# Maxima and scores issued in pairs over both halves of the array, in an attention block with a routed feed-forward layer

## The chip, the cores and the metric

One core of one Trainium2 chip runs the whole program. The metric is the device time of one execution in microseconds (us), from three timed runs of the kernel before. TensorE is called PE below, VectorE DVE, ScalarE ACT, GpSimd POOL, and SyncE, which only issues transfers here, SP.

## The reference, cut to what matters

```python
x = x + attn(layernorm(x))      # x is (1, 2048, 512) float32
x = x + moe(layernorm(x))       # 8 experts, top 2

# attn: 32 heads of 16, 8 groups of keys and values (4 heads share one)
Q = (x @ Wq + bq); K = (x @ Wk + bk); V = (x @ Wv + bv)
scores = einsum('bhqd,bhkd->bhqk', Q, K) / sqrt(16)
out = einsum('bhqk,bhkd->bhqd', softmax(scores, axis=-1), V)
```

The softmax is over 2048 keys for each of 32 x 2048 rows of queries.

## The kernel before

The attention part is worked through in 32 **rounds** `i` (8 groups of keys times 4 chunks of 512 queries). A round has 16 **steps** `kt`, one for each tile of 128 keys. Softmax needs the largest score of each query row first, so the scores are computed twice:

- **Maxima.** A unit `m` of maxima is the product of 128 queries of one head with 1024 keys: two matmuls of 512 columns ("halves" `q` 0 and 1, `max_half`, line 724) into two neighbouring PSUM banks. DVE reduces the 1024 columns to one number per query (L1033). Units alternate between banks 2, 3 and banks 4, 5, so a unit waits until the unit two before it is reduced (`m_done`). There are 32 units for each round; they run one to two rounds ahead of the scores (`maximum_of`).
- **Shift.** When all maxima of a round stand, DVE combines them (L1038), PE transposes them (`max_transpose`, L734), DVE turns them into two rows of negated maxima (`make_shift`, L1047 and L1050), and SP copies these rows into the queries' array `q_st`.
- **Scores.** `score_unit` `u` (L752), four in a step, one per head, multiplies 128 keys by 512 queries. Its contraction also takes in the rows of the shift and rows of ones, so the maximum is already subtracted. ACT applies the exponential (L594).
- **Value product.** `value_product` (L758) multiplies the four tiles of probabilities of the *previous* step by the values. It is eight matmul records on the full array.

Keys and queries are held twice, in partitions 0 to 49 and in partitions 64 to 113 (`HALVES`). A contraction has 16 rows for each of three terms (high part times high part, low times high, high times low) and two rows for shift and ones. Before, **scores use only the lower half** of the array's rows **and maxima only the upper half**.

Score results go round a **ring of three PSUM banks** (`SBANKS`). `RING` lists the 64 scores of a round in order, with two more entries: `outputs` (the transpose of the round's finished outputs, L770) and `maxima` (the transpose L734). An entry waits until the entry three before it has left its bank: a score by ACT's exponential (`p_ready`), `outputs` by DVE's `normalise` (L1057, L1059, semaphore `onorm_ready`), `maxima` by DVE's second half of the shift (`neg_ready`). Every engine works strictly in its written order:

```python
score_unit(i, REP * kt)
if with_max:
    max_half(j, m, 0)
```

At the turn of a round, ACT copies the outputs of the finished round out of PSUM (`copy_outputs`, L584) between its third and its fourth exponential, and this copy waits for the last value product of that round.

Ahead of round 0 there is an **opening stretch**: 46 units of maxima (all 32 of round 0 and 14 of round 1) are mixed with the last 34 of the projection matmuls (L697, two records each).

## Time and profile before

| what | value |
|---|---|
| median of three runs | 1979.53 us (1977.21 to 1979.68) |
| profiled execution | 1979.22 us |
| its span, first to last instruction | 1977.6 us |
| opening stretch, 95.8 to 214.1 us | 118.3 us |
| rounds, 214.1 to 1633 us | 1419 us |
| PE busy share, DVE, ACT | 91%, 72%, 61% |

A busy PE is not a PE at its peak: matmuls overlap, and their ends are modelled. What counts is the distance from the start of one to the start of the next, and what the start waited for. The 1.6 us between the span and the execution's time lie outside the program's own instructions.

### The profile page before, as it was taken

The page shows a single profiled execution, that of the slowest core. Times are in us where ns is not written, and L with a number is a line of the kernel's source. Part 1 is how long each engine was busy: PE and PEld are TensorE (multiplying, and loading weights), DVE is VectorE, ACT ScalarE, POOL GpSimd, SP SyncE. Part 2 cuts the span into 40 slices and gives each one's busy share as a digit, 9 for nine tenths or more (in the row PEclk, how much of TensorE's full clock was granted, in tenths as well). Part 3 has the DMA queues.
Part 4 walks back from the last instruction along what each step waited for, and adds up shares of the span by engine and source line. Part 5 has one row for each costly group of instructions (what it writes and reads, how often), then busy time and mean ns, then how long its engine had stood idle before and what let it go on. Part 6 is the DMA issues. An engine that isn't in the chain of part 4 may idle for free.

```text
span 1977.6 us, 29858 instructions
## 1 busy us (share of the span) xinstructions
PE 1794.1 (91%) x9850; PEld 757.7 (38%) x9851; DVE 1425.9 (72%) x1503; ACT 1204.8 (61%) x2291; POOL 176.4 (9%) x181
## 2 busy tenths in 40 slices
PE   5899999999999999999999999999999998957980
PEld 3533333333333333333333333333333336615870
DVE  4244688888888888888888888888888705562214
ACT  2210577777777777777777777777777773322330
POOL 4310111000000000000000000000000005051006
PEclk9955799999999999999999999999999999977995
DMA  5421633231131113112111111121110004034548
GB/s 185 94 65 34 136 110 110 50 70 22 20 57 20 20 20 57 27 28 50 29 20 20 41 20 20 28 48 23 20 41 4 26 3 152 1 125 157 165 138 255
DMA packets 74072, 123.95 MB, mean 63 GB/s; under 512 B 26600, under 2 KB 29176, under 8 KB 73216
## 3 DMA queue, kind: packets, MB, share of 16 engines
q1 hardware_dynamic: 59616, 79.85, 17.4%
q0 software_dynamic: 11920, 40.93, 6.3%
q10 hardware_dynamic: 2448, 1.84, 0.4%
q8 instruction: 74, 1.21, 0.3%
q14 instruction: 14, 0.11, 0.0%
HBM read 74.22 MB, written 47.84 MB: 62 GB/s over the span
## 4 chain that ended last, share of the span: by engine, by line
PE 83%; DVE 6%; issue 4%; POOL 3%; ACT 2%; DMA 1%; ACTq 0%; SPq 0%; DVEq 0%; POOLq 0%
PE bank L724 29%; PE bank L758 25%; PE bank L752 12%; PE bank L849 7%; PE bank L697 5%; DVE max_kc L1033 4%; POOL slots_x L378 1%; PE bank L770 1%; PE bank L925 1%; POOL xs L387 1%; POOL ys L387 1%; ACT arena_p L594 1%; PE bank L876 1%; PE bank L712 1%; DVE shift L1050 0%
## 5 line engine op out<-in xcount | busy, mean ns | idle before, releaser
L1033 DVE TENSOR_REDUCE max_kc<-bank 128x1 f32<-128x1024 f32 x1024 | 1210.2, 1220 | 235.1 <-PE bank L724 231.0
L594 ACT ACTIVATE arena_p<-bank 128x512 f32<-128x512 f32 x2048 | 1061.5, 601 | 337.0 <-PE bank L752 337.0
L752 PE MATMUL bank<-q_st,k_st 50*128 50x512 f32 x2048 | 788.7, 464 | 44.5 <-DVE shift L1050 38.1
L724 PE MATMUL bank<-k_st,q_st 50*128 50x512 f32 x2048 | 701.6, 454 | 12.2 <-DVE max_kc L1033 8.0
L758 PE MATMUL bank<-arena_p,v_cur 128*32 128x512 f32 x4096 | 553.2, 612 | 0.7 <-ACT arena_p L594 0.7
L724 PEld LDWEIGHTS bank<-k_st,q_st 50*128 50x128 f32 x2048 | 323.4, 192 | 556.5 <-DVE max_kc L1033 515.2
L752 PEld LDWEIGHTS bank<-q_st,k_st 50*128 50x128 f32 x2048 | 339.5, 186 | 239.0 <-ACT arena_p L594 169.1
L758 PEld LDWEIGHTS bank<-arena_p,v_cur 128*32 128x32 f32 x4096 | 80.9, 108 | 132.6 <-ACT arena_p L594 72.2
L697 PE MATMUL bank<-xT,arena_p 128*128 128x512 f32 x160 | 113.5, 842 | 2.8 <-ACT xT L545 2.8
L1173 DVE TENSOR_TENSOR x2T_lo<-bank,x2T_hi 128x512 fp32r<-128x512 f32 x39 | 27.0, 692 | 104.1 <-ACT x2T_hi L600 104.1
L324 POOL COPY v_cur<-v_all 128x256 f32 (+1 forms) x8 | 3.2, 400 | 1105.7 <-PE bank L758 1105.7
L554 ACT ACTIVATE qf<-bank,bq_sb 128x512 f32<-128x512 f32 x16 | 11.0, 687 | 129.5 <-PE bank L697 129.5
L654 ACT ACTIVATE ys<-bank 128x512 f32<-128x512 f32 x39 | 23.4, 599 | 84.4 <-PE bank L849 84.4
L1057 DVE RECIPROCAL o_rec<-bank 128x16 f32<-128x16 f32 x33 | 8.5, 258 | 65.0 <-PE bank L770 65.0
L697 PEld LDWEIGHTS bank<-xT,arena_p 128*128 128x128 f32 x160 | 34.9, 247 | 45.9 <-issue 40.5
L849 PE MATMUL bank<-we_hi,x2T_hi 128*128 x156 | 46.5, 421 | 0.1
L849 PE MATMUL bank<-we_hi,x2T_lo 128*128 x156 | 42.9, 397 | 0.0
L849 PE MATMUL bank<-we_lo,x2T_hi 128*128 x156 | 42.0, 391 | 0.0
L378 POOL DMA_INDIRECT slots_x<-xn,slot_i x32 | 35.1, 1098 | 75.7 <-DVE slot_i L1216 63.6
L338 POOL TENSOR_TENSOR parts<-qf,parts 128x512 fp32r<-128x512 f32 x20 | 25.3, 1266 | 163.6 <-ACT parts L556 163.5
L1262 DVE SCALAR_TENSOR_TENSOR x_all<-xs,g_w,x_all 128x512 f32<-128x512 f32 x16 | 12.0, 751 | 31.2 <-DMA ys<-slots_y,slot_i 31.2
L925 PE MATMUL bank<-ident,xs 128*128 128x128 f32 x156 | 24.3, 280 | 10.1 <-DMA xs<-slots_x 9.8
(149 smaller groups left out, 817.3 us busy)
## 6 DMA issues: line engine op xcount, KB each, us to landing
q_st<-q_parts SPq DMA_DIRECT2D x192, 128.0 KB, 4.8
slots_x<-be_sb POOLq DMA_DIRECT2D x39, 256.0 KB, 2.3
xs<-slots_x SPq DMA_DIRECT2D x39, 256.0 KB, 2.7
slots_y<-ys SPq DMA_DIRECT2D x39, 256.0 KB, 2.0
q_parts<-parts SPq DMA_DIRECT2D x16, 512.0 KB, 2.9
we_raw<-in_L_ffn_expert_w POOLq DMA_DIRECT2D x8, 1024.0 KB, 8.0
k_st<-k_parts SPq DMA_DIRECT2D x48, 128.0 KB, 4.7
heads_out<-o_norm SPq DMA_DIRECT2D x33, 128.0 KB, 2.3
```

Of the source, the lines that this page charges most:

```text
L338: pool.tensor_tensor(parts[:, u, 1, :], qf[:, u, :], parts[:, u, 0, :].bitcast(F32), ALU.subtract).then_inc(parts_ready, 1)
L378: pool.indirect_dma_start(slots_x, bass.IndirectOffsetOnAxis(ap=slot_i[:, a, n:n + 1], axis=0), xn2[:, n % SR, :], None).then_inc(sc_dma[n ...
L387: pool.indirect_dma_start(buf[:, n % SR, :], None, slots_y, bass.IndirectOffsetOnAxis(ap=slot_i[:, a, n:n + 1], axis=0)).then_inc(yt_dma[n ...
L594: act.activation(probs[:, u % PRING, :], bank[:, ring_bank(("score", u)), :], ACT.Exp, scale=SCALE).then_inc(p_ready, 1)
L697: mm = pe.matmul(bank[:, PROJ_BANK[p], :], w, xT[:, c, k, :], start=(k == 0), stop=(k == KD - 1))
L724: return pe.matmul(bank[:, 2 + 2 * (m % 2) + q, :], q_st[64:64 + ROWS, j % SLOTS, h, qt * P:(qt + 1) * P], k_st[64:64 + ROWS, j // NC % KS ...
L752: pe.matmul(bank[:, ring_bank(("score", u)), :], k_st[0:ROWS, i // NC % KSLOTS, kt * P:(kt + 1) * P], q_st[0:ROWS, i % SLOTS, h, :], start ...
L758: mm = pe.matmul(bank[32 * h:32 * h + 32, 6, :], v_cur[:, kt, :], probs[:, (REP * kt + h) % PRING, :], start=(kt == 0), stop=(kt == NKT - 1))
L849: mm = pe.matmul(out_, a(k), w(k), start=(q == 0 and k == 0), stop=(q == 2 and k == KD - 1))
L925: mm = pe.transpose(bank[:, 5 + b, k * P:(k + 1) * P], src[:, k * P:(k + 1) * P], ident[:, :])
L1033: dve.reduce_max(max_kc[:, m:m + 1], bank[:, 2 + 2 * (m % 2):4 + 2 * (m % 2), :].rearrange("p a s -> p (a s)"), AX.X).then_inc(m_done, 1)
L1173: dve.tensor_tensor(x2T_lo[:, b, :, :], bank[:, 5 + b, :].rearrange("p (k s) -> p k s", k=KD), x2T_hi[:, b, :, :], ALU.subtract).then_inc( ...
```

## The change

PE's order in a step becomes: two scores, two units of maxima, two scores, value product. The two scores of a pair take different halves of the array's rows, and so do the two halves of a unit of maxima. The shift rows are therefore needed in both halves (four transfers instead of two), the ones are placed by transfers instead of memsets, and a maximum contracts 48 rows instead of 50. In the ring `outputs` and `maxima` move one score later. DVE does `normalise` after its first reduction of step 3 instead of step 2, and both halves of the shift after the first reduction of step 11 instead of after the first and the second of step 10. The same code of the maxima serves the opening stretch.

```diff
-    ONE = 2 * DK
-    THIRD = ONE + 2
-    ROWS = THIRD + DK
+    CROW = 3 * DK
+    ROWS = CROW + 2
...
-    RING.insert(REP * 2 + 3, ("outputs", 0))
-    RING.insert(REP * MAX_T + 4, ("maxima", 0))
+    RING.insert(REP * 3, ("outputs", 0))
+    RING.insert(REP * (MAX_T + 1) + 1, ("maxima", 0))
...
-            pool.memset(k_st[ONE:THIRD, :, :].bitcast(F32), 1.0).then_inc(ones_ready, 1)
-            pool.memset(k_st[64 + ONE:64 + THIRD, :, :].bitcast(F32), 0.0).then_inc(ones_ready, 1)
-            pool.wait_ge(ones_ready, 2)
+            for r in HALVES:
+                for slot in range(KSLOTS):
+                    pool.dma_start(k_st[r + CROW:r + ROWS, slot, :].rearrange("p (r s) -> p r s", s=P).bitcast(F32),
+                                   ones[0:2, :].unsqueeze(1).to_broadcast([2, T // P, P])).then_inc(ones_ready, 16)
...
-                    pool.memset(q_st[64 + ONE:64 + THIRD, :, :, :].bitcast(F32), 0.0).then_inc(ones_ready, 1)
...
-                for a in range(2):
-                    dst = q_st[ONE + a:ONE + a + 1, j % SLOTS, :, :].bitcast(F32)
-                    sp.dma_start(dst.rearrange("o h (t q) -> o (h t) q", t=TT),
-                                 shift[:, a, :].bitcast(F32)).then_inc(shift_dma, 16)
+                for r in HALVES:
+                    for a in range(2):
+                        dst = q_st[r + CROW + a:r + CROW + a + 1, j % SLOTS, :, :].bitcast(F32)
+                        sp.dma_start(dst.rearrange("o h (t q) -> o (h t) q", t=TT),
+                                     shift[:, a, :].bitcast(F32)).then_inc(shift_dma, 16)
...
-                return pe.matmul(bank[:, 2 + 2 * (m % 2) + q, :], q_st[64:64 + ROWS, j % SLOTS, h, qt * P:(qt + 1) * P],
-                                 k_st[64:64 + ROWS, j // NC % KSLOTS, (2 * half + q) * CH:(2 * half + q + 1) * CH],
+                r = HALVES[q]
+                return pe.matmul(bank[:, 2 + 2 * (m % 2) + q, :], q_st[r:r + CROW, j % SLOTS, h, qt * P:(qt + 1) * P],
+                                 k_st[r:r + CROW, j // NC % KSLOTS, (2 * half + q) * CH:(2 * half + q + 1) * CH],
...
-                pe.matmul(bank[:, ring_bank(("score", u)), :], k_st[0:ROWS, i // NC % KSLOTS, kt * P:(kt + 1) * P],
-                          q_st[0:ROWS, i % SLOTS, h, :], start=True, stop=True).then_inc(s_full, 1)
+                r = HALVES[h % 2]
+                pe.matmul(bank[:, ring_bank(("score", u)), :], k_st[r:r + ROWS, i // NC % KSLOTS, kt * P:(kt + 1) * P],
+                          q_st[r:r + ROWS, i % SLOTS, h, :], start=True, stop=True).then_inc(s_full, 1)
...
                 score_unit(i, REP * kt)
-                if with_max:
-                    max_half(j, m, 0)
                 score_unit(i, REP * kt + 1)
                 if with_max:
-                    max_half(j, m, 1).then_inc(m_full, 1)
+                    max_unit(j, m)
+                    max_unit(j, m + 1)
                 score_unit(i, REP * kt + 2)
+                score_unit(i, REP * kt + 3)
...
-                if with_max:
-                    max_half(j, m + 1, 0)
-                score_unit(i, REP * kt + 3)
-                if with_max:
-                    max_half(j, m + 1, 1).then_inc(m_full, 1)
...
-                        if kt == 2 and half == 0:
+                        if kt == 3 and half == 0:
                             normalise(i)
-
-                        part = 2 * (kt - MAX_T) + half
-                        if 0 <= part < 2 and not last:
-                            make_shift(i + 1, part)
+                        if kt == MAX_T + 1 and half == 0 and not last:
+                            make_shift(i + 1, 0)
+                            make_shift(i + 1, 1)
```

On PE, this is what stands around the transpose of the outputs (L770, step 2 to step 3) in the first round before. L724 is a half of maxima, L752 a score, L758 the value product.

```order
L752 MATMUL bank<-q_st,k_st 128x512
L758 MATMUL bank<-arena_p,v_cur 32x512 x4
L770 MATMUL bank<-ident,o_acc 128x128 x4
L724 MATMUL bank<-k_st,q_st 128x512
L752 MATMUL bank<-q_st,k_st 128x512
L724 MATMUL bank<-k_st,q_st 128x512
L752 MATMUL bank<-q_st,k_st 128x512
```

The same place after the change, where the lines are numbered a little lower (L749 score, L720 maxima, L755 value product, L767 transpose):

```order
L749 MATMUL bank<-q_st,k_st 128x512 x2
L720 MATMUL bank<-k_st,q_st 128x512 x4
L749 MATMUL bank<-q_st,k_st 128x512 x2
L755 MATMUL bank<-arena_p,v_cur 32x512 x4
L767 MATMUL bank<-ident,o_acc 128x128 x4
L749 MATMUL bank<-q_st,k_st 128x512 x2
L720 MATMUL bank<-k_st,q_st 128x512 x4
```

Before, the last score of step 2 and the second unit of maxima of step 2 follow the transpose; after, everything of step 2 is ahead of it, and what follows belongs to step 3.

On DVE, this is the round before the last, which is written out without a loop, before the change. L1033 is a reduction of one unit, L1057 and L1059 are `normalise`, L1038 combines, L1047 and L1050 make the shift.

```order
L1033 TENSOR_REDUCE max_kc<-bank 128x1 x5
L1057 RECIPROCAL o_rec<-bank 128x16
L1059 TENSOR_TENSOR o_norm<-bank,o_rec 128x256
L1033 TENSOR_REDUCE max_kc<-bank 128x1 x13
L1038 TENSOR_REDUCE max_q<-max_kc 128x16
```

And after it (L1025 is the reduction, L1049 and L1051 `normalise`, L1030 combines):

```order
L1025 TENSOR_REDUCE max_kc<-bank 128x1 x7
L1049 RECIPROCAL o_rec<-bank 128x16
L1051 TENSOR_TENSOR o_norm<-bank,o_rec 128x256
L1025 TENSOR_REDUCE max_kc<-bank 128x1 x11
L1030 TENSOR_REDUCE max_q<-max_kc 128x16
```

`normalise` now stands behind seven reductions of its round instead of five. The seventh is the first one of step 3, whose matmuls PE issues only after the transpose.

## Rows read from the trace of the kernel before

**Rows 1.** The page: span, the chain that ended last by engine, and DVE's costliest group

```profile
span 1977.6 us, 29858 instructions
...
PE 83%; DVE 6%; issue 4%; POOL 3%; ACT 2%; DMA 1%; ACTq 0%; SPq 0%; DVEq 0%; POOLq 0%
...
L1033 DVE TENSOR_REDUCE max_kc<-bank 128x1 f32<-128x1024 f32 x1024 | 1210.2, 1220 | 235.1 <-PE bank L724 231.0
```

**Rows 2.** The timeline (start, length, engine) of one regular step, PE and its weight loads

```profile
1003.84 0.50 PE L752 MATMUL bank<-q_st,k_st 50*128 50x512 f32 x1
...
1005.03 0.18 PEld L752 LDWEIGHTS bank<-q_st,k_st 50*128 50x128 f32 x1 [0.43 <-ACT arena_p L594]
...
1005.46 1.06 PE L758 MATMUL bank<-arena_p,v_cur 128*32 128x512 f32 x8
...
1006.46 0.50 PE L752 MATMUL bank<-q_st,k_st 50*128 50x512 f32 x1
```

**Rows 3.** The timeline of DVE in the same step

```profile
1004.60 2.35 DVE L1033 TENSOR_REDUCE max_kc<-bank 128x1 f32<-128x1024 f32 x2 [0.63 <-PE bank L724]
```

**Rows 4.** The timeline behind the transpose of the outputs, step 3

```profile
978.78 0.50 PE L752 MATMUL bank<-q_st,k_st 50*128 50x512 f32 x1
978.99 0.26 DVE L1057 RECIPROCAL o_rec<-bank 128x16 f32<-128x16 f32 x1 [0.29 <-PE bank L770]
979.28 0.42 DVE L1059 TENSOR_TENSOR o_norm<-bank,o_rec 128x256 f32<-128x256 f32 x1
...
979.76 0.50 PE L752 MATMUL bank<-q_st,k_st 50*128 50x512 f32 x1
...
980.41 1.06 PE L758 MATMUL bank<-arena_p,v_cur 128*32 128x512 f32 x8
```

**Rows 5.** The timeline behind the transpose of the maxima

```profile
999.96 0.49 PE L752 MATMUL bank<-q_st,k_st 50*128 50x512 f32 x1
...
1001.86 0.27 DVE L1050 SCALAR_TENSOR_TENSOR shift<-bank,shift 16x128 fp32r<-16x128 f32 x1
1002.16 1.15 SPq L438 DMA_DIRECT2D q_st<-shift  x2
...
1002.84 1.07 PE L758 MATMUL bank<-arena_p,v_cur 128*32 128x512 f32 x8
```

**Rows 6.** The timeline at a round's turn, step 1: exponentials behind the copy

```profile
973.50 2.06 ACT L594 ACTIVATE arena_p<-bank 128x512 f32<-128x512 f32 x4
...
974.57 1.06 PE L758 MATMUL bank<-arena_p,v_cur 128*32 128x512 f32 x8
```

**Rows 7.** Windows of two rounds: length, busy us (count) by engine, PEclk, DMA

```profile
955.70:999.75 44.05, 42.49 (x265) 15.47 (x262) 38.92 (x38) 33.66 (x65) 0.00 (x0) 1.00 0.13 22
...
1043.80:1089.20 45.40, 43.83 (x265) 15.86 (x261) 38.91 (x38) 33.66 (x65) 0.00 (x0) 0.96 0.11 21
```

**Rows 8.** The transposes of maxima by source line, and the second in the timeline

```profile
L734 PE MATMUL bank<-ident,max_q x32: 276/277/380, 180.3 to 1576.5; 128*16 128x128 f32 x32
...
245.70 0.28 PE L734 MATMUL bank<-ident,max_q 128*16 128x128 f32 x1
```

**Rows 9.** Windows around the opening stretch, columns as in rows 7 with PEld second

```profile
97.00:213.00 116.00, 116.00 (x159) 40.79 (x158) 55.78 (x49) 13.81 (x19) 10.52 (x9) 0.50 0.22 62
...
220.60:223.90 3.30, 3.30 (x16) 1.24 (x14) 2.35 (x2) 2.10 (x4) 0.54 (x1) 0.50 0.83 197
224.00:227.00 3.00, 2.97 (x24) 1.43 (x20) 2.03 (x4) 1.73 (x4) 0.00 (x0) 1.00 0.89 152
```

**Rows 10.** The timeline of the opening stretch on PE

```profile
95.80 2.04 PE L724 MATMUL bank<-k_st,q_st 50*128 50x512 f32 x4 [4.09 <-DMA q_st<-q_parts]
...
99.77 1.22 PE L724 MATMUL bank<-k_st,q_st 50*128 50x512 f32 x2
...
100.92 2.07 PE L697 MATMUL bank<-xT,arena_p 128*128 128x512 f32 x2
...
102.92 2.07 PE L724 MATMUL bank<-k_st,q_st 50*128 50x512 f32 x4
```

More of the change, by code:

```diff
@@ L326, in _ @@
             for p, (c, u) in enumerate(PROJ):
-                if p == EARLY:
-                    pool.wait_ge(xn_ready, NKT)
-                    pool.wait_ge(parts_ready, p)
-                    pool.memset(q_st[64 + ONE:64 + THIRD, :, :, :].bitcast(F32), 0.0).then_inc(ones_ready, 1)
-                    pool.wait_ge(ones_ready, 3)
                 if p == EARLY + 4:
@@ L420, in load_keys @@
                 for r in HALVES:
-                    for row, a in ((0, 0), (DK, 0), (THIRD, 1)):
+                    for row, a in ((0, 0), (DK, 0), (2 * DK, 1)):
                         sp.dma_start(k_st[r + row:r + row + DK, g % KSLOTS, :].bitcast(F32), src[a]).then_inc(done, 16)
@@ L428, in load_queries @@
                 for r in HALVES:
-                    for a in range(2):
-                        sp.dma_start(q_st[r + a * DK:r + (a + 1) * DK, slot, :, :].bitcast(F32), src[a]).then_inc(q_dma, 16)
-                    sp.dma_start(q_st[r + THIRD:r + ROWS, slot, :, :].bitcast(F32), src[0]).then_inc(q_dma, 16)
+                    for row, a in ((0, 0), (DK, 1), (2 * DK, 0)):
+                        sp.dma_start(q_st[r + row:r + row + DK, slot, :, :].bitcast(F32), src[a]).then_inc(q_dma, 16)
                 sp.wait_ge(q_dma, 16 * NQD * (j + 1))
@@ L435, in place_shift @@
                 sp.wait_ge(neg_ready, 1 + j + 1)
-                for a in range(2):
-                    dst = q_st[ONE + a:ONE + a + 1, j % SLOTS, :, :].bitcast(F32)
-                    sp.dma_start(dst.rearrange("o h (t q) -> o (h t) q", t=TT),
-                                 shift[:, a, :].bitcast(F32)).then_inc(shift_dma, 16)
-                sp.wait_ge(shift_dma, 1 + 32 * (j + 1))
+                for r in HALVES:
[3 more added lines that the diff above has]
+                                     shift[:, a, :].bitcast(F32)).then_inc(shift_dma, 16)
+                sp.wait_ge(shift_dma, 1 + 64 * (j + 1))
             def store_heads(i):
@@ L779, in _ @@
             pe.wait_ge(k0_dma, 16 * NKD)
-            pe.wait_ge(ones_ready, 3)
+            pe.wait_ge(ones_ready, 16 * KSLOTS * len(HALVES))
             pe.wait_ge(q_dma, 16 * NQD)
@@ L804, in attention_step @@
                 if kt == 0:
-                    pe.wait_ge(shift_dma, 1 + 32 * (i + 1))
+                    pe.wait_ge(shift_dma, 1 + 64 * (i + 1))
                 if kt == SPLIT and with_max:
@@ L1045, in make_shift @@
                     dve.wait_ge(mT_full, j + 1)
-                    dve.wait_ge(shift_dma, 1 + 32 * j)
+                    dve.wait_ge(shift_dma, 1 + 64 * j)
                     dve.tensor_scalar(shift[:, 0, :], maxima, -1.0, None, ALU.mult).then_inc(step_m, 1)
```

## The prediction, made before the changed kernel was run

> **What bounds the kernel now.** I read the page first. PE carries 83% of the chain that ended last, and DVE's reductions are busy 1210 of 1978 us and wait for PE for most of the rest [rows 1]. So the question is what sets PE's pace in a step. The timeline of one regular step shows it [rows 2]. The step's pace is 2.62 us from one score (1003.84) to the same place of the next step (1006.46), and the bare work is not what fills it. The score at 1005.03 had to wait until ACT had emptied the ring's bank of the score at 1003.84, three entries earlier: 1.19 us. The value product follows 0.43 later, and the next step 1.00 after that. 1.19 + 0.43 + 1.00 = 2.62. DVE needs 2.35 for its two reductions [rows 3] and idles the rest.
>
> Three places in a round are longer, and they are where the change acts: the outputs' transpose, the maxima's transpose, and the copy at the round's turn. A usual round takes 44.05 us; one in which the granted clock dipped takes 45.40 [rows 7]. Between the transpose at 245.7 and the last at 1576.5 lie 30 rounds and 1330.8 us [rows 8]; (1330.8 - 30 x 44.05) / 1.35 gives 7 dips. The opening stretch ran at half the clock throughout: 0.50 with PE busy 116 of 116 us [rows 9].
>
> **The regular step does not get shorter.** In the new order scores 0 and 1 leave together, then two units of maxima, then scores 2 and 3. Score 3 takes the bank of score 0, again three entries back, again 1.19 us after it; then 0.43 and 1.00. The loop is the same 2.62 us, with maxima of the same count inside it. The price is 0 for some 500 steps, covered by ACT's return of a bank. If that cover were gone, the step would fall to DVE's two reductions.
>
> **Outputs' transpose, +1.46 us a round.** The ring entry three behind `outputs` waits for `normalise`. Before, `normalise` ran right away (978.99), because DVE had done its reduction before the transpose: the value product came 980.41 - 978.78 = 1.63 after the first score [rows 4]. After, DVE must first reduce the first unit of step 3, which PE issues behind the transpose. From the step's first score: the unit whose last half has PE's second slot can be reduced after 1004.60 - 1003.84 = 0.76 [rows 2, 3]; the reduction takes 1.13 (2.35 for two, 1.22 for one [rows 1, 3]); `normalise` 979.70 - 978.99 = 0.71; the handover to PE 0.06 (979.76); then 0.43 to the value product. That makes 3.09 against 1.63. Score 2, and score 3 and the value product behind it, stand in PE's queue meanwhile. It happens in 31 rounds (the last has no maxima): 45 us.
>
> **Maxima's transpose, +0.06 a round.** Before, 1002.84 - 999.96 = 2.88 from score to value product [rows 5]. After: 0.76 + 1.13 + two shift halves of 0.27 + 0.03 between them + 0.06 + 0.43 = 2.95. 31 rounds: 2 us.
>
> **The round's turn, +0.49 a round.** ACT's copy of the outputs holds up its fourth exponential; before, the next step's third score waited for just that one, which cost under 0.1 us. After, it is score 3 of step 1 that waits, for the exponential of score 0, one place further in ACT's queue. Exponentials follow each other every (2.06 - 0.60) / 3 = 0.49 (four in 2.06, one in 0.60), so the value product at 974.57 comes 0.49 later [rows 6]. 31 rounds: 15 us. Together the rounds grow by 62 us.
>
> **The opening stretch, about -57 us.** Before, both halves of a unit use the same rows of the array and run one after the other. A block of two matmuls lasts 1.22, one of four 2.07 [rows 10], so a further matmul costs 0.43. Side by side, a unit saves 0.43: 46 x 0.43 = 20 us, and 118 becomes 98, if the clock stays. The clock is the larger question. It was down through 116 us of unbroken work, in which 2.00 of 3.15 us (100.92 to 102.92, after 99.77 to 100.92) were projections on all rows and the rest on half of the rows [rows 9, 10]. It came back right after 220.60 to 223.90, where pairs filled both halves and value products the whole array, at the same busy share of 1 [rows 9]. So the same busy share went once with 0.50 for 116 us and once with a rise; what differed is that both halves worked. After the change both halves work in the opening stretch too: projections for 2.00 of 2.72 us, a full pair for most of the rest. I therefore take it that the clock rises there as it did in the rounds, some 10 us after their first score at 214.1, so from about 106 us on; that is an inference from two stretches, hence a rival below. Then PE's 98 us halve to 49, and DVE's floor is 46 x 1.13 = 52. As units come in lumps and one engine waits for the other at times I take 56, plus 5 lost in the 10 us before the rise: 61, so -57. The bound with the clock down all the way is -20.
>
> The Trainium skill, page "TensorE: Matmul & The Clock Gate", Part 1, says the clock depends on how busy PE has recently been. The trace disagrees for 97 to 213, busy throughout at 0.50. By busy time alone the new order gives no reason for a rise, and the stretch would save 20 us instead of 57: the first rival.
>
> **Clock dips in the rounds, +32 us.** A dip cost 1.35 us and came in 7 of 30 rounds; the windows show it in the round from 1043.80, whose transpose is followed by the shift's stall [rows 7, 8]. After the change there are two such stalls a round, the new one with PE idle about as long. At the same odds there would be 14 dips in all (+10 us), with one at every stall 62 (+74). The two stalls lie 8 steps apart and the new one is preceded by the short transposes, so I go above equal odds: half of all, 31, so 24 more, 24 x 1.35 = 32.
>
> **Small edits at 0.** Two shift transfers more: SP issued two in 1.15 us at 1002.16 [rows 5], now four in 2.3, needed at the next round's start, five steps of 2.62 later; without that cover +1.2 a round. Next on SP are loads of queries that are needed a round or more later. On POOL memsets become eight transfers early on, and the later memset goes; PE's first maxima wait 4.09 us for the queries' own transfer, at 95.80 [rows 10], so neither is waited for. Contracting 48 rows instead of 50 changes no streamed column: the columns per matmul stay 512. The last 23 steps have no maxima but the same 2.62 loop: 0.
>
> **Sum.** 1977.6 + 62 - 57 + 32 = 2014.6, and 1.6 outside the span: 2016. The profiled execution (1979.2) is within 0.4 us of the median.
>
> **Rivals.**
> - *Clock stays down in the opening stretch* (22%). For it: half the clock held through 116 us of unbroken work. Against: the rise behind 220.60 to 223.90 [rows 9]. Time 2016 + 37 = 2053. The Trainium skill, page "TensorE: Matmul & The Clock Gate", leads to the same.
> - *The regular step falls to DVE's pace* (faster than before; 10%). If a ring bank came back within about 0.8 us of score 0, or score 3's wait lay in time that is idle anyway, the step would be bound by DVE: 2.35 instead of 2.62, 0.27 x 480 = -130 us, about 1885. It decides where that wait ends; against it stands the 1.19 from score to bank, which the new order does not touch [rows 2].
> - *Near cancellation* (7%): the stalls as computed and the clock up early (-57 + 62), but no dip more and the opening at its floor of 52: 1978 to 1985.
> - *Pairs of scores do not overlap* (the change doesn't do what it says; 3%): four further slots of 0.23 or so in a step, of which 0.5 us show: about 2270. Against: the doubling is seen only within one half [rows 10], and matmuls on different halves leave together in every step.
> - The forecast: 58%, 1984 to 2062 by itself, from no further dip to one at nearly every stall.
>
> **Numbers.** The range 1983 to 2062 leaves out the fast and the very slow case and a few per cent on each edge. 0.2% (4 us) is about what a measurement of this kernel tells from no change. Faster: 10% + 2% of the cancellation; same 5%; slower 83%.
>
> **What would show it.** In the changed profile: value products 2.62 apart in regular steps; behind the outputs' transpose the value product 3.1 after the first score, with PE waiting for `o_norm`; at the maxima's transpose 2.9 to 3.0; 0.5 more in step 1. Rounds of 46.1 without a dip and 47.4 with one. The opening stretch from 95.8 to about 156, PEclk 1.00 from about 104. I am wrong if the regular step leaves 2.62, if the clock stays 0.50 there, or if the dips number fewer than 14 or more than 50.

## The result, and the profile after

The changed kernel takes 2063.07 us (median of four runs, 2033.09 to 2075.42), the kernel before, run beside it, 1979.61 (1977.21 to 1980.9). The ratio is 1.0325, with a 95% interval of 1.0233 to 1.0417: slower. That ratio leaves out the two longest runs of the changed kernel, whereas its profile is of one of them (2072.01 us), so the ratio stands for about 2044 us and the sums below for 2070. What separates the four executions is mostly the clock: by their mean granted clocks (0.949, 0.935, 0.920 and 0.919) they spent some 207, 267, 331 and 336 us at half of it, an estimate (twice the missing share, times the span), for 2033, 2054, 2072 and 2075 us.

From the page of the kernel after (its span, and the shares of the chain that ended last) and from its groups of instructions by line, which answer to [rows 1]:

```profile
span 2070.4 us, 29923 instructions
PE 79%; issue 6%; ACT 5%; DVE 4%; POOL 3%; DMA 1%; ACTq 1%; SPq 0%; DVEq 0%; POOLq 0%
L1025 DVE TENSOR_REDUCE max_kc<-bank 128x1 f32<-128x1024 f32 x1024 | 1210.3, 1219 | 315.7 <-PE bank L720 309.9
L749 PE MATMUL bank<-q_st,k_st 50*128 50x512 f32 x2048 | 705.1, 501 | 129.6 <-DVE o_norm L1051 53.1 <-DVE shift L1042 47.9 <-ACT arena_p L589 16.8
```

PE's share of the chain fell from 83% to 79%. DVE's reductions are busy for the same 1210 us; they wait 316 us for PE instead of 235. The last row names the new idle time of PE: 53.1 us for `o_norm`, which the kernel before does not wait for in this way.

The span grew by 92.8 us. The transposes of the maxima (L730, before L734) cut it into three parts, as in [rows 8]:

```profile
L730 PE MATMUL bank<-ident,max_q x32: 276/277/278, 133.0 to 1643.1; 128*16 128x128 f32 x32
```

| part | before | after | difference |
|---|---|---|---|
| start, to the second transpose of a round (182.3) | 245.7 | 182.3 | -63.4 |
| 30 rounds, to the last transpose (1643.1) | 1330.8 | 1460.8 | +130.0 |
| last round and all behind it | 401.1 | 427.3 | +26.2 |

The windows of the kernel after: two rounds (one without a dip of the clock, one with), the opening stretch in two pieces, all 30 rounds, and the last round in two pieces. Columns: stretch, length, busy time (and instructions) of PE, PEld, DVE, ACT and POOL, granted clock, DMA share, GB/s.

```profile
663.60:710.60 47.00, 42.97 (x265) 15.55 (x261) 38.95 (x38) 33.75 (x66) 0.00 (x0) 1.00 0.12 21
710.60:758.80 48.20, 44.32 (x266) 16.14 (x262) 39.01 (x38) 33.82 (x66) 1.15 (x2) 0.96 0.33 58
91.00:96.00 5.00, 4.96 (x10) 1.82 (x10) 3.32 (x3) 0.00 (x0) 0.00 (x0) 0.50 0.85 315
96.00:149.00 53.00, 52.58 (x153) 17.48 (x151) 50.27 (x47) 13.82 (x19) 10.57 (x9) 1.00 0.33 80
182.30:1643.10 1460.80, 1342.19 (x7826) 487.00 (x7822) 1163.91 (x1107) 1014.35 (x1950) 29.02 (x52) 0.95 0.16 34
1640.00:1662.00 22.00, 17.72 (x101) 5.32 (x97) 0.56 (x2) 16.81 (x34) 0.00 (x0) 1.00 0.01 2
1663.00:1718.00 55.00, 50.85 (x163) 13.61 (x161) 2.88 (x3) 26.97 (x52) 0.00 (x0) 0.50 0.01 3
```

A round without a dip is 47.0 us, where [rows 7] has 44.05. The opening stretch ran at the full clock from 96.0 on and lasted 58.8 us (91.0 to 149.8) instead of 118.3. The last round fell to half the clock at 1662.8, which the kernel before did not.

**A regular step** after, from the timeline of all engines:

```profile
1193.79 0.50 PE L749 MATMUL bank<-q_st,k_st 50*128 50x512 f32 x2
1194.40 2.06 ACT L589 ACTIVATE arena_p<-bank 128x512 f32<-128x512 f32 x4 [0.63 <-PE bank L749]
1194.57 2.36 DVE L1025 TENSOR_REDUCE max_kc<-bank 128x1 f32<-128x1024 f32 x2
1195.05 0.18 PEld L749 LDWEIGHTS bank<-q_st,k_st 50*128 50x128 f32 x1 [0.47 <-ACT arena_p L589]
1195.47 1.07 PE L755 MATMUL bank<-arena_p,v_cur 128*32 128x512 f32 x8
1196.47 0.18 PEld L749 LDWEIGHTS bank<-q_st,k_st 50*128 50x128 f32 x2 [0.84 <-ACT arena_p L589]
```

Score 0 starts at 1193.79, its exponential 0.61 later. Score 3 gets the bank back at 1195.05, 1.26 after score 0, where [rows 2] has 1.19; then 0.42 and 1.00. The loop is 2.68 instead of 2.62.

**Behind the outputs' transpose** (L767) after, as against [rows 4]:

```profile
687.71 0.49 PE L749 MATMUL bank<-q_st,k_st 50*128 50x512 f32 x2
688.49 1.22 DVE L1025 TENSOR_REDUCE max_kc<-bank 128x1 f32<-128x1024 f32 x1 [0.91 <-PE bank L720]
689.63 0.25 DVE L1049 RECIPROCAL o_rec<-bank 128x16 f32<-128x16 f32 x1
689.91 0.42 DVE L1051 TENSOR_TENSOR o_norm<-bank,o_rec 128x256 f32<-128x256 f32 x1
690.39 0.50 PE L749 MATMUL bank<-q_st,k_st 50*128 50x512 f32 x2 [1.71 <-DVE o_norm L1051]
690.82 1.06 PE L755 MATMUL bank<-arena_p,v_cur 128*32 128x512 f32 x8
```

DVE reduces first (688.49) and normalises after it (689.63), while PE stands still for 1.71 us. From first score to value product it is 3.11 us.

Over all rounds, by medians, the distance between value products went from 2.62 to 2.69 in a regular step, from 3.22 to 4.70 in the one that holds the outputs' transpose, from 4.09 to 4.19 in the one behind the maxima's, and from 2.70 to 3.18 in step 1. The three places make 1.48 + 0.10 + 0.48 = 2.06 us a round; the other steps, 13 x 0.07, make the rest of the 2.93 by which a round without a dip grew. Thirty times 2.93 is 88 of the 130 us. The other 42 are the clock, in short stretches at half of it that are called dips here. By the clock's records in the trace they went from 7 (23.9 us in all) to 31 (143.4 us; one of them, of 3.4 us, lies ahead of the thirty rounds), and what the rounds lose beside their undisturbed length from 1330.8 - 30 x 44.05 = 9 to 1460.8 - 30 x 46.98 = 51 us. Each microsecond at half the clock within the thirty rounds cost 0.37 to 0.39.

### The profile page after: what moved, and what is told of

Read it like the earlier page. It is cut to its first block, busy times and chain, and to the rows that moved or that the text cites. A ratio compares the mean times of both kernels' runs of the same rounds, so it can differ in the third digit from the quotient of the medians.

```text
span 2070.4 us, 29923 instructions
## 1 busy us (share of the span) xinstructions
PE 1812.4 (88%) x9850; PEld 757.5 (37%) x9851; DVE 1419.8 (69%) x1503; ACT 1209.1 (58%) x2291; POOL 160.2 (8%) x186
## 4 chain that ended last, share of the span: by engine, by line
PE 79%; issue 6%; ACT 5%; DVE 4%; POOL 3%; DMA 1%; ACTq 1%; SPq 0%; DVEq 0%; POOLq 0%
PE bank L749 28%; PE bank L755 27%; PE bank L720 10%; PE bank L841 7%; ACT arena_p L589 4%; PE bank L692 3%; POOL slots_x L373 1%; PE bank L767 1%; PE bank L917 1%; POOL xs L382 1%; POOL ys L382 1%; DVE o_norm L1051 1%; DVE max_kc L1025 1%; PE bank L707 1%; PE bank L868 1%
## 5 line engine op out<-in xcount | busy, mean ns | idle before, releaser
L1025 DVE TENSOR_REDUCE max_kc<-bank 128x1 f32<-128x1024 f32 x1024 | 1210.3, 1219 | 315.7 <-PE bank L720 309.9
L749 PE MATMUL bank<-q_st,k_st 50*128 50x512 f32 x2048 | 705.1, 501 | 129.6 <-DVE o_norm L1051 53.1
L755 PE MATMUL bank<-arena_p,v_cur 128*32 128x512 f32 x4096 | 592.8, 653 | 0.0
L749 PEld LDWEIGHTS bank<-q_st,k_st 50*128 50x128 f32 x2048 | 286.5, 194 | 787.8 <-ACT arena_p L589 569.9
L720 PE MATMUL bank<-k_st,q_st 48*128 48x512 f32 x2048 | 360.6, 426 | 4.8 <-DMA q_st<-q_parts 4.2
L720 PEld LDWEIGHTS bank<-k_st,q_st 48*128 48x128 f32 x2048 | 203.7, 196 | 114.3 <-DVE max_kc L1025 94.8
L755 PEld LDWEIGHTS bank<-arena_p,v_cur 128*32 128x32 f32 x4096 | 82.8, 111 | 133.6 <-ACT arena_p L589 79.4
L692 PE MATMUL bank<-xT,arena_p 128*128 128x512 f32 x160 | 80.5, 626 | 2.8 <-ACT xT L540 2.8
L1049 DVE RECIPROCAL o_rec<-bank 128x16 f32<-128x16 f32 x33 | 8.2, 248 | 78.2 <-PE bank L767 78.2
L692 PEld LDWEIGHTS bank<-xT,arena_p 128*128 128x128 f32 x160 | 27.5, 192 | 31.7 <-issue 27.9
L579 ACT ACTIVATE o_acc<-bank 128x512 f32<-128x512 f32 x33 | 19.7, 598 | 22.7 <-PE bank L755 22.7
```

The costliest lines, as they stand in the source:

```text
L692: mm = pe.matmul(bank[:, PROJ_BANK[p], :], w, xT[:, c, k, :], start=(k == 0), stop=(k == KD - 1))
L720: return pe.matmul(bank[:, 2 + 2 * (m % 2) + q, :], q_st[r:r + CROW, j % SLOTS, h, qt * P:(qt + 1) * P], k_st[r:r + CROW, j // NC % KSLOTS ...
L749: pe.matmul(bank[:, ring_bank(("score", u)), :], k_st[r:r + ROWS, i // NC % KSLOTS, kt * P:(kt + 1) * P], q_st[r:r + ROWS, i % SLOTS, h, : ...
L755: mm = pe.matmul(bank[32 * h:32 * h + 32, 6, :], v_cur[:, kt, :], probs[:, (REP * kt + h) % PRING, :], start=(kt == 0), stop=(kt == NKT - 1))
L1025: dve.reduce_max(max_kc[:, m:m + 1], bank[:, 2 + 2 * (m % 2):4 + 2 * (m % 2), :].rearrange("p a s -> p (a s)"), AX.X).then_inc(m_done, 1)
```

## The experiments

Twelve kernels ran. Medians and ratios are against the kernel before unless a sentence says otherwise; "tail" is the third part of the table above. Diffs are against the changed kernel unless said.

**1. Normalise one unit earlier** (`norm2`). In DVE's round:

```diff
-                        if kt == 3 and half == 0:
+                        if kt == 2 and half == 1:
                             normalise(i)
```

> The changed kernel with one edit: DVE does normalise after its second reduction of step 2 instead of its first of step 3. Theory (the stall behind the outputs' transpose is DVE's reduction of a unit that PE issues only after that transpose): the step there falls from 4.70 to about 3.3 us, a round without a clock dip from 46.98 to about 45.6, and the dips behind this transpose vanish (some 10 of 30); time about 2053 - 43 - 15 = 1995 us. Rival (the stall is the ring's or ACT's): the step stays at 4.70 and the time above 2030.

2030.19 us (2014.43 to 2036.29), ratio 1.0244 (1.0188 to 1.03), 35 us more than expected. In the timeline of this kernel the order on DVE is turned round:

```profile
679.74 0.26 DVE L1049 RECIPROCAL o_rec<-bank 128x16 f32<-128x16 f32 x1 [0.34 <-PE bank L767]
680.04 0.42 DVE L1051 TENSOR_TENSOR o_norm<-bank,o_rec 128x256 f32<-128x256 f32 x1
680.38 2.34 DVE L1025 TENSOR_REDUCE max_kc<-bank 128x1 f32<-128x1024 f32 x2
```

That step is 3.19 again instead of 4.70, a round 45.46 instead of 46.98, and the 30 rounds 1415.6 instead of 1460.8: the stall's 1.5 us, thirty times. The dips did not go with it. There are 21 instead of 31, but they last 6.8 or 10.2 us each, all but the first start behind the maxima's transpose, and they total 157 us. Their cost in the thirty rounds is about the same: 1415.6 - 30 x 45.46 = 52, against 51 in the changed kernel and 44 to 46 in three more whose rounds have its order (`one_inc`, `opening_one_half`, `pool_memsets`, below).

**2. Shift one unit earlier** (`shift10`).

```diff
-                        if kt == MAX_T + 1 and half == 0 and not last:
+                        if kt == MAX_T and half == 1 and not last:
                             make_shift(i + 1, 0)
                             make_shift(i + 1, 1)
```

> The changed kernel with one edit: both halves of the shift after DVE's second reduction of step 10, so ahead of the first reduction of step 11. Theory (the stall behind the maxima's transpose is the reduction that stands between): the step there falls from 4.19 to about 2.95, a round without a dip from 46.98 to about 45.7, the dips behind that transpose vanish; time about 2000 us. Rival (the chain transpose, shift, ring is long by itself): less than half of that, and above 2025.

2036.0 us (2027.64 to 2040.09), ratio 1.0291 (1.0265 to 1.0317), 36 us more than expected. The step behind the maxima's transpose fell from 4.19 to 2.89. The shortest round is 45.67, the dips (25, 167 us in all) cost 1423.4 - 30 x 45.67 = 53, now all but the first behind the outputs' transpose. In the profiled executions each stall alone is thus worth its own length (45 and 39 us in thirty rounds) and nothing more; by the ratios the gain is less, from about 2044 to 2028 and 2037 us. The stall that is left keeps the clock falling.

**3. Both, and the outputs' copy two exponentials later** (`three_moves`).

```diff
-                    if u == 3:
+                    if u == 5:
                         copy_outputs(i)
```

> The changed kernel with normalise in step 2, the shift in step 10 and ACT's copy of the outputs two exponentials later (before the sixth of a round instead of the fourth). Theory: all three stalls of a round go (4.70 to 3.3, 4.19 to 2.95, 3.18 to about 2.75), a round is 43.8 to 44.0 us, with next to no clock dips, since nothing idles PE for over 1 us; opening stretch unchanged at 59: about 1901 us, faster than before the change by 4%. Rival (clock dips come from the pair order itself, not from the stalls): dips stay near 30, about 1940.

1916.59 us (1915.11 to 1918.43), ratio 0.9683 (0.9666 to 0.97). The windows of this kernel: one round, the 30 rounds, and a stretch of the last round.

```profile
1000.00:1043.80 43.80, 43.33 (x263) 15.70 (x262) 38.95 (x37) 33.53 (x66) 1.15 (x2) 1.00 0.18 46
180.70:1494.30 1313.60, 1299.90 (x7826) 470.50 (x7822) 1164.62 (x1107) 1005.95 (x1950) 29.02 (x52) 1.00 0.18 38
1504.00:1524.00 20.00, 18.64 (x63) 5.06 (x63) 0.08 (x1) 10.05 (x20) 0.00 (x0) 0.50 0.00 0
```

A round is 43.8, with no dip in any of the thirty. The rounds gave back 147 us: 3.2 x 30 = 96 by the three stalls and all 51 of the dips. The copy was moved in the same kernel, so what it contributed to the end of the dips is not shown: no kernel moved `normalise` and the shift alone. So the loss in the special steps is one of where DVE and ACT do three small things, not of the pairing; the pairing only moved PE's work so that their old places were wrong. The time is 16 us over the 1901 expected, and the tail, with its last round at half the clock for 58 us, is 419.9 instead of 401.1. Three things are left: the step of 2.69, the clock of the last round, and the start, where transfers and memsets get in the way (experiments 10 to 12).

**4. One completion signal for scores 0 and 1** (`one_inc`). The step is longer because ACT starts 0.61 us after score 0; in the kernel before it is 0.54 after the score that its loop goes through. One reading was that two signals in quick succession hold the first one up.

```diff
+                if h == 1:
+                    mm.then_inc(s_full, 2)
+                elif h != 0:
+                    mm.then_inc(s_full, 1)
```

> The changed kernel, but of scores 0 and 1 only the second signals ACT, by 2 (scores 2 and 3 signal singly as before). The regular step is 2.69 us where 2.62 was forecast, and ACT starts 0.61 instead of 0.54 after the first score. Theory a (two matmuls that end together and both signal delay the signal): ACT starts 0.54 after it again, step 2.62, a round without a dip 45.9, some 30 us less. Theory b (the pair itself is later, whichever matmul signals): step 2.69, ACT at 0.61, no difference beyond the scatter of the dips.

2058.33 us (2053.19 to 2066.95), ratio 1.0406 (1.0371 to 1.0441). ACT starts 0.62 after score 0, a round is 47.08. This reading fell.

**5. The scores all in one half** (`scores_one_half`), on top of `three_moves`: another reading was that a score in the other half, or beside its neighbour, is slower itself.

```diff
-                r = HALVES[h % 2]
+                r = 0
```

> The kernel with the three moves, but all scores in the lower half of the rows, so that the two of a pair follow one another; the order and the maxima in both halves stay. Theory d: ACT still starts 0.61 after score 0, step 2.69 plus at most 0.02 (0.23 more of matmuls on PE, hidden in the 1.26 us wait for score 0's bank), about 1900 to 1916 us. Rival (two scores side by side end later): ACT 0.54 after score 0, step 2.62. For the last round, which has no maxima and ran at half the clock for 58 us with pairs (tail 420 us behind the last transpose of maxima against 401 before the change): if the pairs are what lets the clock drop, it stays at 1.00 here and the tail is about 402; if the moved waits are, it drops here too.

1924.35 us (1905.93 to 1937.77), ratio 0.9747 (0.9678 to 0.9815). The step stays 2.69 and ACT's start 0.61: this reading fell too. One thing changed in the profiled execution: the last round kept nearly the full clock (0.94 on average, the window below), with a tail of 407.2 us.

```profile
1498.00:1556.00 58.00, 52.43 (x247) 18.14 (x246) 3.00 (x4) 42.70 (x83) 0.00 (x0) 0.94 0.01 3
```

That execution is the shortest of four (1905.93 us). The median lies above the 1900 to 1916 expected, and two executions (1934.59 and 1937.77) had a mean granted clock of 0.946 and 0.945 instead of 0.961; where they lost it was not traced.

**6. The order of ACT's two waits** (`wait_order`), on top of `three_moves`. Every fourth exponential waits twice, for its score and for the value product that frees its row of probabilities. In the changed kernel that exponential is the one of score 0, through which the loop now goes. That value product is the one four steps earlier, so the second wait has long been met when the score comes, but in ACT's program it stands behind the first.

```diff
-                    act.wait_ge(s_full, UNITS * i + u + 1)
                     if u % REP == 0:
                         act.wait_ge(pv_done, NKT * i + u // REP + 1)
+                    act.wait_ge(s_full, UNITS * i + u + 1)
```

> The kernel with the three moves, and in ACT's program one swap: before every fourth exponential (that of score 0) ACT waits first for the free probability buffer (pv_done, long satisfied) and then for the score, instead of the other way round. Theory d (the 0.07 us by which the regular step is longer is this extra wait, which stands between the score's signal and the exponential of score 0, the score on which the loop now hangs, and not on the one on which it hung before): ACT starts 0.54 instead of 0.61 after score 0, step 2.62 instead of 2.69, round 43.79 - 1.1 = 42.7, time 1916.6 - 32 = 1884 us. Rival (two scores side by side end later): 0.61, 2.69, 1916 us.

1889.47 us (1869.42 to 1894.63), ratio 0.9521 (0.9451 to 0.9591). The timeline of a step:

```profile
899.93 0.50 PE L748 MATMUL bank<-q_st,k_st 50*128 50x512 f32 x2
900.46 2.07 ACT L588 ACTIVATE arena_p<-bank 128x512 f32<-128x512 f32 x4 [0.54 <-PE bank L748]
901.11 0.18 PEld L748 LDWEIGHTS bank<-q_st,k_st 50*128 50x128 f32 x1 [0.31 <-ACT arena_p L588]
901.54 1.06 PE L754 MATMUL bank<-arena_p,v_cur 128*32 128x512 f32 x8
902.53 0.50 PE L748 MATMUL bank<-q_st,k_st 50*128 50x512 f32 x2
```

ACT starts 0.53 after score 0, the bank is back after 1.18, the step is 2.60, a round 42.58. This is the cause of the longer step: a wait that was already met, standing behind the one that matters. The rounds gained 1313.7 - 1277.9 = 36 us; the median gained less, since the last round was now at half the clock for 81.9 us and the tail grew to 429.9. One of the four executions (1869.42 us) had a mean granted clock of 0.960 instead of the 0.948 of the profiled one, so this loss is not in every execution.

```profile
1471.00:1552.00 81.00, 74.54 (x238) 23.58 (x238) 4.95 (x7) 36.60 (x71) 6.44 (x6) 0.50 0.11 34
```

**7. The opening stretch with one half only** (`opening_one_half`): the changed kernel, but up to the first round both matmuls of a unit use the upper rows, as before.

```diff
-                r = HALVES[q]
+                r = 64 if opening[0] else HALVES[q]
```

> The changed kernel, but in the opening stretch both halves of a unit use the same (upper) rows of the array, as before the change. Theory (work on both halves lets the clock rise there): PEclk 0.50 through the stretch, which takes 117 to 119 us instead of 59; time 2053 + 59 = 2112 us. Rival (the clock rose for another reason, such as the earlier start or an accident of timing): PEclk 1.00 and 60 to 70 us.

2114.39 us (2109.35 to 2129.21), ratio 1.0692 (1.064 to 1.0743).

```profile
93.00:209.00 116.00, 116.00 (x159) 40.74 (x158) 55.77 (x49) 13.83 (x19) 10.54 (x9) 0.50 0.22 62
```

The opening stretch is 118.3 us again, at half the clock throughout, and the rest is unchanged. With the same projections between them, 46 units in both halves bring the clock up within 5 us of the first maxima, and 46 units in one half leave it down for 133 us. The Trainium skill, page "TensorE: Matmul & The Clock Gate", Part 1, ties the clock to how busy PE has been; this stretch, busy for 116 of 116 us, disagrees.

**8. The opening stretch alone** (`opening_only`): arrays and opening as changed; the order in the rounds, the ring, `normalise` and the shift as in the kernel before.

```diff
-                r = HALVES[q]
+                r = HALVES[q] if opening[0] else 64
...
-                r = HALVES[h % 2]
+                r = 0
```

> The order of the rounds as before the change (scores in the lower half, maxima in the upper, ring, normalise and shift as before), and only the opening stretch as after it: both halves of a unit side by side. Layout, ones by transfer and four shift transfers stay as changed. Theory: rounds as before (44.05 us, 7 or so dips of 1.35), opening 59 instead of 118 us with the clock back at 1.00 within 10 us, start some 5 us earlier: 1979.5 - 64 = 1915 us. Rival (four shift transfers or the layout cost something in the rounds, too): above 1930.

1936.44 us (1925.57 to 1940.52), ratio 0.9768 (0.9731 to 0.9805). The opening stretch is 58.9 and a round 44.03, both as expected, but the time is 21 us over the 1915 expected.

```profile
178.40:1533.80 1355.40, 1308.63 (x7829) 477.97 (x7825) 1165.17 (x1108) 1010.64 (x1950) 29.69 (x53) 0.97 0.18 38
```

The miss is all in the rounds: 13 stretches of half clock with 92.2 us in all, where the kernel before has 7 with 23.9, though the rounds are the same to 0.02 us. They cost 1355.4 - 30 x 44.03 = 34 us, 0.37 for each microsecond, close to the 0.39 of the kernel before. The four transfers of the shift cost nothing that shows: this kernel has them and its round is 44.03. Why the same round has more and longer dips here stays open.

**9. The same, with the shift earlier** (`opening_shift`; the diff is against `opening_only`): `opening_only` with both `make_shift` calls one unit earlier than their old second place, at `kt == MAX_T and half == 0`, so that the stall in [rows 5] goes.

```diff
-                        part = 2 * (kt - MAX_T) + half
-                        if 0 <= part < 2 and not last:
-                            make_shift(i + 1, part)
+                        if kt == MAX_T and half == 0 and not last:
+                            make_shift(i + 1, 0)
+                            make_shift(i + 1, 1)
```

> As the kernel with the order of before in the rounds and the new opening, and in addition both halves of the shift directly after DVE's first reduction of step 10. Theory: the step behind the maxima's transpose falls from 4.09 by about 1.2 us, since only the first reduction of step 10 is ahead of the shift; that stall was where all dips began, so they go too: 1915 - 31 x 1.2 - 9 = 1870 us. Rival (the dips do not need that stall): 1878 or more with dips elsewhere.

1870.63 us (1869.09 to 1870.84), ratio 0.9447 (0.9431 to 0.9462). The step behind the maxima's transpose fell from 4.09 to 2.82, a round to 42.67 at its shortest (42.73 to 42.80 in the others), and one dip is left, ahead of the thirty rounds.

```profile
182.70:1465.60 1282.90, 1274.25 (x7829) 463.93 (x7825) 1163.07 (x1108) 1006.65 (x1950) 29.03 (x52) 1.00 0.19 39
```

**10. POOL's memsets back at the start** (`pool_memsets`, one execution): two memsets of two rows behind the eight transfers of ones.

```diff
+            for n in range(2):
+                pool.memset(k_st[0:2, :, :].bitcast(F32), 0.0).then_inc(pool_step, 1)
+                pool.wait_ge(pool_step, 11 + n)
```

> The changed kernel with two memsets of 2 x 8192 on POOL behind the transfers of the ones, as long as those that the change took out. Theory (a memset on POOL holds up DVE's normalisation of the first tiles, which took 7.65 us for four before and 1.92 after): DVE's four take over 6 us again, PE's first transposes start 4 or more us later than 17.8. Rival (the transfers of the weights set the start): DVE's four take 1.9 us and PE starts at 17.8.

2064.66 us. Timelines of the first 30 us, the kernel before first, then after, then this one. DVE's `TENSOR_SCALAR` x4 are the four operations on the first 512 rows of the input, for which PE waits.

```profile
12.69 6.92 POOL L319 MEMSET k_st<- 2x8192 f32 x1
13.61 7.65 DVE L1017 TENSOR_SCALAR arena_p<-x_all,mv,rstd 128x512 f32<-128x512 f32 x4 [0.16 <-DVE rstd L1013]
```

```profile
9.11 5.82 ACTq L530 DMA_DIRECT2D arena_p<-in_L_attn_bv  x4
17.01 1.92 DVE L1009 TENSOR_SCALAR arena_p<-x_all,mv,rstd 128x512 f32<-128x512 f32 x4 [0.16 <-DVE rstd L1005]
```

```profile
10.50 14.06 POOL L323 MEMSET k_st<- 2x8192 f32 x2
15.62 10.12 DVE L1013 TENSOR_SCALAR arena_p<-x_all,mv,rstd 128x512 f32<-128x512 f32 x4 [0.16 <-DVE rstd L1009]
24.89 1.33 PE L686 MATMUL bank<-ident,arena_p 128*128 128x128 f32 x5 [5.86 <-DVE arena_p L1013]
```

DVE's four operations take 7.65, 1.92 and 10.12 us, and where they are long they lie beside a memset. In the kernel before one of them took 6.28 us and an ordinary one 0.53. The first maxima came at 95.80, 91.04 and 99.56, so a memset beside these operations lengthens the start. How much of the 4.8 us between the first two it explains is less sure: in the ten kernels with the changed start the first maxima come between 89.11 and 94.07, so the gain is 2 to 7 us, and the third start lies outside that spread. The Trainium skill, page "SBUF — State Buffer", "Who interferes with whom", says that POOL and some DVE operations lock one shared pair of ports for a whole instruction; the trace agrees: the operation of 6.28 us starts at 13.61, and the memset ends at 19.61. It then ends itself 0.28 us later, and in `pool_memsets` two operations (2.07 and 7.22 us) end 0.27 and 0.28 us after the memset beside them.

The start has a second term, which the change added. In the kernel after, ACT's four issues take 5.82 us instead of 2.63, beside the transfers of ones, and DVE starts 3.4 later. All eleven kernels with these transfers at the start have 5.8 to 8.2 us there; the two below that issue them later have 2.62 and 2.49.

**11 and 12. What is left put together** (`pairs_best`, `shift_ones_late`). The first is `wait_order` with the scores of the last round all in the lower half, and with the transfers of ones issued at POOL's sixth projection. The second is `opening_shift` with the late ones.

```diff
-                r = HALVES[h % 2]
+                r = HALVES[h % 2] if i < N - 1 else 0
```

> Order in pairs with the three moves and ACT's waits swapped, and two edits more: in the last round, which has no maxima, all scores use the lower half only, and the transfers of the ones are issued on POOL after its fifth subtraction instead of at the start. Theory: rounds of 42.6 us without dips, the last round at PEclk 1.00, the tail behind the last transpose of maxima 402 us instead of 430, the start some 2 to 3 us earlier as ACT's issues of the weights do not queue behind the ones: 1889 - 28 - 3 = 1858 us. If the clock drops in the last round all the same, 1870 to 1885.

> Order of before in the rounds, new opening, shift after the first reduction of step 10, and the ones issued late on POOL as well. Theory: 1870.6 less the 2 to 3 us of the start: 1867 us. If the transfers of the ones do not slow the start, 1870.

`pairs_best`: 1858.07 us (1854.9 to 1861.49), ratio 0.9392 (0.9373 to 0.941). `shift_ones_late`: 1867.6 (1864.39 to 1870.49), ratio 0.9443 (0.9424 to 0.9462). Both are as expected. The last round of `pairs_best`:

```profile
1458.00:1518.00 60.00, 52.49 (x277) 18.23 (x276) 4.12 (x7) 44.64 (x87) 0.75 (x1) 1.00 0.06 20
```

It keeps the full clock, the tail is 399.6 instead of 429.9, and PE's first matmul comes at 15.24 instead of 18.89. What the late ones give to the whole time is not resolved: the first maxima come at 90.97 and 91.15, within the spread of the ten kernels above, and the ratios 0.9443 of `shift_ones_late` and 0.9447 of `opening_shift` do not differ. This is the fastest version, 6.1% below the kernel before; but of these 6.1% the opening stretch and the shift's place alone give 5.5 (`opening_shift`), and they need no pairs of scores.

## Why the prediction was right or wrong

The direction and the likeliest case were right, the size was not: 2016 us against a span that gives 2072, 2063.07 as the median (1 us above the range) and about 2044 by the ratio. By its own steps, for the profiled execution:

- **"The regular step does not get shorter", price 0.** This is the step of the sum that failed. It is right that nothing is won, but "again 1.19 us after it" was carried over from a loop through another score. Score 0 is the one whose exponential waits twice. The bank comes back after 1.26, the step is 2.69: 13 x 0.07 x 30 = 27 us in the rounds. `wait_order` shows the cause; `one_inc` and `scores_one_half` exclude the other two readings. The kernel's own code held it: the loop moved from a score with one wait to one with two. The prediction had named a regular step other than 2.62 as a sign that it was wrong; by that sign it was, in this step.
- **Outputs' transpose, +1.46.** Measured +1.48, and 3.11 against 3.09 from first score to value product. `norm2` takes just this back.
- **Maxima's transpose, +0.06.** Measured +0.10. That it is small only says that the old stall stayed: with the shift one unit earlier it goes (-1.30).
- **The turn, +0.49.** Measured +0.48. Moving the copy took 0.39 of it back (3.18 to 2.79 in `three_moves`).
- **Opening stretch, -57.** Measured -59.5. The inference that with both halves at work the clock comes up was right for this stretch, and `opening_one_half` shows it by itself. The rival that went by busy time alone fell.
- **Dips, +32.** Their number was forecast exactly (31), by luck: 24 of them stand behind the maxima's transpose and 6 behind the outputs', not half at each stall, and the number differs from kernel to kernel (26 to 30 in the three others with this order of the rounds). The 1.35 us for one was short: several last 6.8 us and one 20.5, so that they cost 51 us in all, +42. These are numbers of the profiled execution; the two shorter ones spent 64 and 124 us less at half the clock, by the estimate above.
- **"The last 23 steps" at 0.** Wrong by 26 us in the profiled execution, and by 11 to 12 in the three other kernels with the same last round (tails of 412.5 to 413.5). The prediction looked at their loop and not at their clock. At half the clock a step takes 4.15 us, as the rows of the kernel after show.

```profile
1690.65 1.93 PE L755 MATMUL bank<-arena_p,v_cur 128*32 128x512 f32 x8
1694.80 1.93 PE L755 MATMUL bank<-arena_p,v_cur 128*32 128x512 f32 x8
```

- **"Neither is waited for", the memsets.** Wrong by 4.8 us (2 to 7 with the spread of the start) the other way. The prediction looked for who waits for the memsets' result, and not at who runs slower beside them.

The sum of what was missed, in us: 28 in the undisturbed rounds (88 measured, 30 x 2.01 = 60 forecast; nearly all of it the regular steps) + 10 (dips) + 26 (tail) - 6 (start and opening) - 2 (the 31st round, counted in the tail) = 56, which is the difference of 92.8 measured and 37 forecast.

The dips have no settled cause. Shown is that moving one of a round's two long stalls away leaves their cost and moving both, with the copy, ends them (`norm2` and `shift10` against `three_moves`); that nearly all start where PE has just stood still, for 1.6 to 1.7 us in the order of pairs and for 1.27 in the order of before; that without this stall the thirty rounds have none there either (`opening_shift`); and that the same round can have 7 or 13 of them (`opening_only`). Not shown is what decides whether a given stall is followed by one, and why they last longer where one stall was removed.

The clock of the last round, scores with no maxima between, follows the pairs more clearly. In the profiled executions of all eight kernels with pairs there it fell to half in stretches of 34 to 82 us in all: the changed one 72, `norm2` 68, `shift10` and `opening_one_half` 41, `three_moves` 58, `one_inc` and `pool_memsets` 34, `wait_order` 82. In the six with these scores in one half it is 0 to 21. Two of the six differ from a kernel with pairs by little else: `scores_one_half` has 21 where `three_moves` has 58, and `pairs_best`, which changed the start as well, has 0 where `wait_order` has 82. That the pairs are the cause is thus likely. It is not settled: the amount differs from 34 to 82 for the same last round, two executions of `scores_one_half` had a lower clock than any of `three_moves`, and one of `wait_order` a higher one than the rest.

## What to carry to other kernels

When work on one engine is reordered, list what the other engines do at fixed places in their own order and move it too: here moving three such lines gave 147 us in the rounds and turned +3% into -3%. When a loop between two engines passes through a different instruction than before, count that instruction's waits, and put the wait that is met last in time last in the code. And look at the clock of every stretch by itself, the thinly filled ones at both ends first; the change's largest gain and one of its losses lay there.

## What the runs showed of the hardware that was not expected

- PE busy for 116 of 116 us in `opening_one_half` was granted 0.50 (1.2 GHz); the same units spread over both halves had 1.00 (2.4 GHz) 5 us after they began.
- A wait that has already been met, behind the wait that matters, delayed ACT by 0.08 us each time (0.61 against 0.53), 27 to 36 us in all.
- Two signals of 1, or one of 2, made no difference to that (0.614 against 0.622).
- One DVE operation of 0.53 us took 6.28 us beside a memset of two rows on POOL (7.22 in `pool_memsets`), and ended 0.28 us after the memset.
- Four issues of transfers on ACT took 5.8 to 8.2 us in the eleven kernels in which POOL issues eight transfers of ones at the start, and 2.5 to 2.6 in the three in which it does not.
- Dips of the clock in the rounds lasted up to 20.5 us and cost 0.34 to 0.39 us for each microsecond at half clock; removing one of two stalls left their cost the same, removing both (and moving the copy) removed it.
